# Edge projection with 64 rows in alternating array halves, and inverse roots of the node stage by ScalarE's square root

### Which function is being tuned?

```python
xn = layernorm(x)
# edge convolution (gnn)
msg  = relu(xn[src] + edge_attr_64 @ We + be)          # 100000 x 256, edge_attr has 64 columns
aggr = segment_sum(msg, dst, num_segments=6250)
h    = relu(relu((xn + aggr) @ W1 + b1) @ W2 + b2) + xn
gnn  = layernorm(h) * gamma + beta
# nodes
x = x + gnn + mix(xn)
x = x + experts_by_attention(layernorm(x))              # 131072 more edges
```

### What was edited?

Three things change together. The bias of the edge projection is added to the rows ahead of the gather: a second array `xb_dram` holds `xn + be`, made in the first stage by GpSimd (three quarters) and VectorE (the last one), and the gather reads it. The projection therefore has 64 rows, not 65; its blocks lie in partitions 0 to 63 and 64 to 127 in turn, and successive products use the two halves of the array and two PSUM banks. In the node stage the bias `gb2` is added by TensorE (a product with a matrix whose first row is one), and the inverse root of the variance is ScalarE's square root, a reciprocal and one step of Newton in place of a start from the bits and three steps. VectorE's order is kept; ScalarE takes the roots ahead of the normalizations.

```diff
 norm_and_indices:
+        xb = sb("xb", [P, 2, Q + 1, D])
+        be = sb("be", [P, D])
 sync:
                     sp.dma_start(M["xn_dram"][a * P:b * P, :].rearrange("(t p) d -> p t d", p=P), xn[:, a:b, :]).then_inc(s_out, 16)
+                    sp.wait_ge(s_xb, q + 1)
+                    sp.dma_start(M["xb_dram"][a * P:b * P, :].rearrange("(t p) d -> p t d", p=P), xb[:, q % 2, 0:b - a, :]).then_inc(s_xo[q % 2], 16)
                 sp.wait_ge(s_out, 64)
+                for b in range(2):
+                    sp.wait_ge(s_xo[b], 32)
 scalar:
+                act.dma_start(be[:, :], A["be"].partition_broadcast(P)).then_inc(s_be, 16)
 gpsimd:
+                pool.wait_ge(s_be, 16)
+                for q in range(3):
+                    a, b = quarter(q)
+                    pool.wait_ge(s_xn, q + 1)
+                    if q >= 2:
+                        pool.wait_ge(s_xo[q % 2], 16)
+                    nc.gpsimd.tensor_tensor(xb[:, q % 2, 0:b - a, :], xn[:, a:b, :], be[:, None, :].broadcast_to([P, b - a, D]), ALU.add).then_inc(s_xb, 1)
 vector:
+                dve.wait_ge(s_be, 16)
+                dve.wait_ge(s_xo[1], 16)
+                a, b = quarter(3)
+                dve.wait_ge(s_xb, 3)
+                nc.vector.tensor_tensor(xb[:, 1, 0:b - a, :], xn[:, a:b, :], be[:, None, :].broadcast_to([P, b - a, D]), ALU.add).then_inc(s_xb, 1)

 conv_and_mixer:
-        we = sb("we", [ED + 1, D])
+        we = sb("we", [2 * ED, D])
-        eaT = sb("eaT", [ED + 1, 2, B, W1E])
+        eaT = sb("eaT", [2 * ED, 2, 2, HB // 2, W1E])
 sync, load_ea:
-                        sp.wait_ge(s_e, 2 * (k - 2) + 2)
-                    sp.dma_start(eaT[0:ED, k % 2, :, :].rearrange("c b e -> c (b e)"),
-                                 A["eaT"][:, k * (B * W1E):(k + 1) * (B * W1E)]).then_inc(s_ea[k % 2], 16)
+                        sp.wait_ge(s_e, 4 * (k - 2) + 4)
+                    half = A["eaT"][:, k * (B * W1E):(k + 1) * (B * W1E)].rearrange("c (x r n) -> c x r n", x=2, r=2)
+                    for r in range(2):
+                        sp.dma_start(eaT[r * ED:(r + 1) * ED, k % 2, :, :, :].rearrange("c x j e -> c x (j e)"), half[:, :, r, :]).then_inc(s_ea[k % 2], 16)
 gpsimd, gather:
-                        pool.indirect_dma_start(xg[:, k % NB, b, :], None, M["xn_dram"],
+                        pool.indirect_dma_start(xg[:, k % NB, b, :], None, M["xb_dram"],
 tensor, project:
-                    for b in range(HB):
-                        t = pe.matmul(ps_e[x][:, b * D:(b + 1) * D], eaT[:, k % 2, x * HB + b, :], we[:, :], start=True, stop=True)
-                    t.then_inc(s_e, 1)
+                    for j in range(HB // 2):
+                        for r in range(2):
+                            b = r * (HB // 2) + j
+                            t = pe.matmul(ps_e[x][:, b * D:(b + 1) * D], eaT[r * ED:(r + 1) * ED, k % 2, x, j, :], we[r * ED:(r + 1) * ED, :], start=True, stop=True)
+                            if j == HB // 2 - 1:
+                                t.then_inc(s_e, 1)
 vector, add_rows:
-                    dve.wait_ge(s_e, 2 * k + x + 1)
+                    dve.wait_ge(s_e, 4 * k + 2 * x + 2)

 nodes:
 tensor, fall:
-                        pe.wait_ge(s_gr, i)
+                        pe.wait_ge(s_hg, i)
                     for t in range(tiles(i)):
+                        pe.matmul(ps_n[:, t, :], pick[:, :], gb2[:, :], start=True, stop=False)
                         for k in range(KD):
-                            m = pe.matmul(ps_n[:, t, :], g1[:, b, k, t * P:(t + 1) * P], gw2[:, k, :], start=(k == 0), stop=(k == KD - 1))
+                            m = pe.matmul(ps_n[:, t, :], g1[:, b, k, t * P:(t + 1) * P], gw2[:, k, :], start=False, stop=(k == KD - 1))
 scalar:
+                def roots(n, i):
+                    b, T = i % 2, tiles(i)
+                    act.wait_ge(s_mv[n], i + 1)
+                    nc.scalar.activation(sd[:, n, b, 0:T], mv[:, n, b, 0:T, 1], ACT.Sqrt, bias=M["eps"][:, 0:1]).then_inc(s_sd[n], 1)
...
                     if i + 1 <= NG:
                         rise(i + 1)
+                    if i <= NG:
+                        roots(0, i)
+                    if 0 <= i - 1 <= NG:
+                        roots(1, i - 1)
                     if i <= NG:
                         normal(i)
 vector, root:
-                    rsqrt(nc, d, rs[:, n, b, 0:T], mv[:, n, 0:T, 1], rt[:, n, 0:T], ri[:, n, 0:T], s_rt[n])
+                    r, v, t = sd[:, n, b, 0:T], mv[:, n, b, 0:T, 1], rt[:, n, 0:T]
+                    dve.wait_ge(s_sd[n], i + 1)
+                    d.done(nc.vector.tensor_scalar(v, v, EPS, -0.5, ALU.add, ALU.mult))
+                    d.done(nc.vector.reciprocal(r, r))
+                    d.last()
+                    d.done(nc.vector.tensor_tensor(t, r, r, ALU.mult))
+                    d.last()
+                    d.done(nc.vector.tensor_tensor(t, t, v, ALU.mult))
+                    d.last()
+                    nc.vector.scalar_tensor_tensor(rs[:, n, b, 0:T], t, 1.5, r, ALU.add, ALU.mult).then_inc(s_rt[n], 1)
 vector, fallen:
-                    nc.vector.tensor_tensor(hg[:, b, 0:T, :], ps_n[:, 0:T, :], gb2[:, None, :].broadcast_to([P, T, D]), ALU.add).then_inc(s_gr, 1)
                     dve.wait_ge(s_xl[b], 16 * (i // 2 + 1))
-                    dve.wait_ge(s_gr, i + 1)
-                    nc.vector.scalar_tensor_tensor(hg[:, b, 0:T, :], hg[:, b, 0:T, :], 0.0, xl[:, b, 0:T, :], ALU.max, ALU.add).then_inc(s_hg, 1)
+                    nc.vector.scalar_tensor_tensor(hg[:, b, 0:T, :], ps_n[:, 0:T, :], 0.0, xl[:, b, 0:T, :], ALU.max, ALU.add).then_inc(s_hg, 1)
```

More of the change, by code:

```diff
@@ L109, in build @@
         M["xn_dram"] = dram("xn_dram", [NP, D])
+        M["xb_dram"] = dram("xb_dram", [NP, D])
         M["om_dram"] = dram("om_dram", [P, NT, D])
@@ L166, in norm_and_indices @@
         x_sb = xn
+        Q = (NT - 1) // 4
+        xb = sb("xb", [P, 2, Q + 1, D])
+        be = sb("be", [P, D])
         bst = sb("bst", [P, NT, 6])
@@ L186, in norm_and_indices @@
         s_out = sem("s_out")
+        s_be = sem("s_be")
+        s_xb = sem("s_xb")
+        s_xo = [sem(f"s_xo{b}") for b in range(2)]
         s_id = sem("s_id")
@@ L191, in norm_and_indices @@
         order = ["src1", "dst1"]
-        Q = (NT - 1) // 4
         def quarter(q):
@@ L688, in unit @@
                         sp.dma_start(M["order"].rearrange("(p c) o -> p (c o)", p=P), key[:, 0, :].bitcast(I32)).then_inc(s_put, 16)
-                sp.dma_start(we[0:ED, :], A["We"]).then_inc(s_w, 16)
-                sp.dma_start(we[ED:ED + 1, :], mm(A["be"], 1)).then_inc(s_w, 16)
+                for r in range(2):
+                    sp.dma_start(we[r * ED:(r + 1) * ED, :], A["We"]).then_inc(s_w, 16)
                 load_ea(0)
@@ L740, in project @@
                     if x == 0:
-                        pe.wait_ge(s_ea[k % 2], 16 * (k // 2 + 1))
+                        pe.wait_ge(s_ea[k % 2], 32 * (k // 2 + 1))
                     if k:
                         pe.wait_ge(s_sum, 2 * (k - 1) + x + 1)
-                    for b in range(HB):
-                        t = pe.matmul(ps_e[x][:, b * D:(b + 1) * D], eaT[:, k % 2, x * HB + b, :], we[:, :], start=True, stop=True)
-                    t.then_inc(s_e, 1)
+                    for j in range(HB // 2):
+                        for r in range(2):
+                            b = r * (HB // 2) + j
+                            t = pe.matmul(ps_e[x][:, b * D:(b + 1) * D], eaT[r * ED:(r + 1) * ED, k % 2, x, j, :], we[r * ED:(r + 1) * ED, :], start=True, stop=True)
+                            if j == HB // 2 - 1:
+                                t.then_inc(s_e, 1)
                 def add_up(k, x):
@@ L897, in _ @@
                 pe.wait_ge(s_w, 32)
-                pe.wait_ge(s_pre, 3)
                 for x in range(2):
@@ L1030, in _ @@
                 c.done(nc.vector.memset(far[:, :], 0.0))
-                c.done(nc.vector.memset(eaT[ED:ED + 1, :, :, :], 1.0))
                 nc.vector.memset(zer[:, :], 0.0).then_inc(s_blocks, 1)
@@ L1749, in nodes @@
         bst = sb("bst2", [P, 2, G, 6])
-        mv = sb("mv2", [P, 2, G, 2])
+        mv = sb("mv2", [P, 2, 2, G, 2])
         rs = sb("rs2", [P, 2, 2, G])
+        sd = sb("sd2", [P, 2, 2, G])
+        pick = sb("pick", [P, P])
         nm = sb("nm2", [P, 2, 2, G])
         rt = sb("rt2", [P, 2, G])
-        ri = sb("ri2", [P, 2, G], I32)
         ha = sb("ha", [P, 2, G, 2, HC])
@@ L1769, in nodes @@
         s_go = sem("s_go_n")
-        s_gr = sem("s_gr_n")
         s_hg = sem("s_hg_n")
+        s_pick = sem("s_pick_n")
+        s_mv = [sem(f"s_mv_n{n}") for n in range(2)]
+        s_sd = [sem(f"s_sd_n{n}") for n in range(2)]
         s_rt = [sem(f"s_rt_n{n}") for n in range(2)]
@@ L1891, in _ @@
                 pe.wait_ge(s_w, 16 * 9)
+                pe.wait_ge(s_pick, 2)
                 for i in range(NG + 4):
@@ L1959, in moments @@
                     for t in range(T):
```

(19 more changed lines are left out.)

### Where does the old version spend its time?

How to read it: one execution, slowest core, us unless ns; L and a number is a source line. 1 busy time by engine, 2 the same in 40 slices (tenths; PEclk the granted TensorE clock), 3 DMA queues, 4 the chain that set the end, 5 groups by cost and what they waited for, 6 DMA issues and landing times. The chain is left out here.

```text
span 3080.6 us, 32206 instructions
## 1 busy us (share of the span) xinstructions
PE 2336.2 (76%) x10462; PEld 1765.9 (57%) x10462; DVE 1584.3 (51%) x3177; ACT 756.0 (25%) x1226; POOL 1712.7 (56%) x1686
## 2 busy tenths in 40 slices
PE   2788898999999899999976749999999992000008
PEld 2566787677777777777754536666666671000006
DVE  6776555556555545564549953433433431002994
ACT  1222333233333222333313322121121110000015
POOL 0534565555555555655524427777777777776411
PEclk9788999999999999999997759999999996555559
DMA  6643446533433333433323233322222222112637
GB/s 200 199 122 103 124 130 213 166 111 110 118 103 111 112 94 105 114 108 95 92 87 100 85 72 69 58 51 52 58 52 51 58 52 31 17 17 39 194 96 309
DMA packets 246450, 314.05 MB, mean 102 GB/s; under 512 B 96867, under 2 KB 194809, under 8 KB 245275
## 3 DMA queue, kind: packets, MB, share of 16 engines
q0 software_dynamic: 68416, 133.35, 18.3%
q1 hardware_dynamic: 133482, 138.19, 14.7%
q10 hardware_dynamic: 44400, 40.56, 4.2%
HBM read 241.05 MB, written 70.90 MB: 101 GB/s over the span
## 5 line engine op out<-in xcount | busy, mean ns | idle before, releaser
L720 POOL DMA_INDIRECT c_xg<-xn_dram,src x784 | 802.1, 1023 | 669.9 <-PE ps_a L756 444.7
L2108 POOL DMA_INDIRECT er<-row_dram,gi x784 | 741.9, 946 | 240.6 <-issue 219.0
L745 PE MATMUL ps_e<-c_we,c_eaT 65*128 65x256 f32 x1568 | 410.8, 409 | 105.2 <-DVE c_xg L1075 100.3
L745 PEld LDWEIGHTS ps_e<-c_we,c_eaT 65*128 65x128 f32 x1568 | 308.0, 203 | 185.6 <-issue 143.0
L2504 PE MATMUL ps_c<-eo,shift 128*128 128x256 f32 x294 | 68.2, 389 | 441.5 <-ACT shift L2468 437.8
L756 PE MATMUL ps_a<-c_xg,c_inwin 128*128 128x256 f32 x1568 | 388.2, 392 | 0.0
L2163 PE MATMUL ps_em<-zT_all,ew 128*128 128x512 f32 (+1 forms) x832 | 351.6, 575 | 26.3 <-DMA eb_r<-in_eb 25.9
L2182 PE MATMUL ps_en<-ew,hid 128*128 128x256 f32 x1568 | 347.0, 379 | 0.6 <-DVE deg L2298 0.6
L756 PEld LDWEIGHTS ps_a<-c_xg,c_inwin 128*128 128x128 f32 x1568 | 306.9, 199 | 66.0 <-issue 24.7
L2182 PEld LDWEIGHTS ps_en<-ew,hid 128*128 128x128 f32 x1568 | 297.5, 190 | 61.0 <-issue 23.2
L2504 PEld LDWEIGHTS ps_c<-eo,shift 128*128 128x128 f32 x294 | 56.0, 194 | 453.4 <-issue 446.0
(11 more groups left out here) (287 smaller groups left out, 2790.2 us busy)
## 6 DMA issues: line engine op xcount, KB each, us to landing
c_eaT<-in_eaT SPq DMA_DIRECT2D x98, 256.0 KB, 4.0
eo_dram<-eo ACTq DMA_DIRECT2D x48, 512.0 KB, 3.0
eo<-eo_dram SPq DMA_DIRECT2D x8, 2048.0 KB, 12.6
c_xg<-xn_dram,src POOLq DMA_INDIRECT x784
er<-row_dram,gi POOLq DMA_INDIRECT x784
c_xl<-xn_dram SPq DMA_DIRECT2D x24, 512.0 KB, 4.7
c_xm<-xm_dram SPq DMA_DIRECT2D x24, 512.0 KB, 4.3
erow<-c_none ACTq DMA_DIRECT2D x1, 10240.0 KB, 46.0
```

The costliest lines, as they stand in the source:

```text
L720: pool.indirect_dma_start(xg[:, k % NB, b, :], None, M["xn_dram"], bass.IndirectOffsetOnAxis(ap=M["src1"][:, k * B + b:k * B + b + 1], axi ...
L745: t = pe.matmul(ps_e[x][:, b * D:(b + 1) * D], eaT[:, k % 2, x * HB + b, :], we[:, :], start=True, stop=True)
L2108: pool.indirect_dma_start(er[:, r, b, :], None, M["row_dram"], bass.IndirectOffsetOnAxis(ap=gi[:, r, b:b + 1], axis=0)).then_inc(s_get[r], 16)
```

### How fast was the old version?

| | |
|---|---|
| median of 3 runs | 3090.12 us (3083.9 to 3092.37) |
| profiled execution | 3082.35 us, span 3080.6 us |
| granted TensorE clock, mean | 0.874 |
| busy: PE / PEld | 2336.2 us (76%) / 1765.9 us (57%) |
| busy: DVE / ACT / POOL | 1584.3 (51%) / 756.0 (25%) / 1712.7 us (56%) |
| edge projection (L745) on PE | 410.8 us busy, 105.2 us idle before, 100.3 of it ended by DVE c_xg |
| gather of source rows (L720) on POOL | 802.1 us busy, 784 instructions |

### Faster or slower?

Change in run time: -4.3%.

The changed kernel takes 2952.99 us (median of 8 runs, 2950.47 to 2955.67), the kernel before in the same comparison 3085.83 us (median of 8): a ratio of 0.957, 95% interval 0.9555 to 0.9586. The profiled executions have spans of 3080.6 and 2951.6 us, 129.0 us apart.

What follows compares the result with a forecast made beforehand. The prediction took TensorE to bound the edge stage and VectorE the node stage. Its terms summed as 3090 − 100 − 38 + 12 = 2964 us, range 2890 to 3050.

Steps and rivals of the forecast that it cites:

- -100 for the edge stage: Edge stage: two blocks at once save TensorE 167 us, less losses to array changes and waits for VectorE; 100 us remain.
- -38 for the nodes: Node stage: bias addition and cheaper roots save 3.4 us a group, taken as 2.9 us × 13 = 38 us.
- +12 for the first stage: First stage: GpSimd adds three quarters in series to 67 us, VectorE's follows; edge stage starts some 12 us later.
- eight records at about 0.21 us, two at once, 0.85 us x 196 = 167 us: Edge projection: half a step takes TensorE 1.89 us; halving it saves about 0.85 us in each of 196, 167 us.
- more to waits for VectorE: Edge stage: part of the 167 us lost to waits that already end most of the projection's idle time; not sized separately.
- The prediction's case against the change: Halves do not overlap, array changes cost 0.1 us each (39 us), table swaps eat node gain: about 3140 us; slower 0.05.
- the two roots: Node stage: each root's 2.45 us becomes five instructions, about 0.9 us, plus a ScalarE round trip, about 0.45 us; 1.1 saved.
- The bias addition: Node stage: VectorE's 1.22 us a group goes, TensorE doing it in four more products a group.
- the swaps in each group: Node stage, in the slower case: the square root swaps ScalarE's table each group, eating the node gain.

### Why was the prediction right, and where it was not?

**Main cause.** The kernel became 133 us faster (3085.83 to 2952.99 us, ratio 0.957) because the edge stage, bounded by TensorE, runs two projections at once in the two halves of the array. With everything else of the change kept and all blocks put in the lower half, the kernel took 3130.61 us, 178 us more than the changed kernel, and the eight records of half a step (a float32 product makes two) started one by one, 216 ns apart, 1615 ns from first to last where the changed kernel has 758 ns. The edge stage went from 1510.7 us before to 1393.1 us.

**The total.** 2964 us were forecast, 2953 measured. The three terms were -100 for the edge stage, -38 for the nodes and +12 for the first stage; the traces show -117.6, -37.2 and +22.7 us, and +3.1 us behind them. Two terms were off by 11 and 18 us on opposite sides, so the sum is better than its parts. Part of that is luck: about 30 us of the edge stage's gain came from TensorE's clock, which the prediction did not count.

**The edge stage: halving right, the loss put in the wrong place.** The step "eight records at about 0.21 us, two at once, 0.85 us x 196 = 167 us" holds: the records start in pairs every 216 ns where they started singly, and with all blocks in the lower half TensorE had 164.0 us more work than in the changed kernel. (Work is busy time at full clock: what falls into the lower clock level, where a record takes twice as long, counts half.) The prediction then took off 67 us, some of it for changes between the whole array and its halves and "more to waits for VectorE". It is the other way round. With the lower half alone, where nothing overlaps, TensorE had 58.2 us more work than in the kernel before and the edge stage was 57.9 us longer, and its starts show why: about 0.28 us a half step lost on going in and out of the halved array, 55 us in 196 half steps. (The prediction's case against the change, in which the halves do not overlap, priced these changes at 39 us.) TensorE's idle time rose by 18 us, and its waits for VectorE, which the prediction read off the 100 us of idle time ahead of the projection, by 9 us of that, from 100.3 to 109.4. That they rose so little because VectorE works through its own list of pieces is argued, not shown.

The prediction has no term for the clock. The edge stage ran 176.1 us at the lower of TensorE's two clock levels before and 123.3 us after, which is worth 29.9 us of TensorE's busy time. The four parts give the stage's 117.6 us: 164.0 for the overlap, less 58.2 for the changes of the array, less 18 of idle time, and 29.9 from the clock. Without the last, by estimate, the stage would have gained 88 us and the kernel would have taken about 2983 us. The time at the lower level was 123 to 142 us in every profiled execution in which halves overlapped and 176 and 179 us in the two without; why is open.

The Trainium skill, "TensorEngine Tiling (Array Packing)", Key Properties, states that changing the tiling mode drains TensorE, while the tiles of one mode run independently. The trace agrees in that the halves overlap and that time is lost at each change, and puts 0.28 us on each pair of changes here.

**What was not needed: the turns.** With both blocks of one half in a row the kernel took 2952.54 us, the same. In all 196 half steps of that run the signal of the lower half's last product, which is second of four in the program, came on one of the last two records to start. Two halves behave as two streams, within this half step at least, and blocks in different halves are what counts, not their order.

The Trainium skill, "TensorE: Matmul & The Clock Gate", The mechanism, has it that products start and end strictly in the program's order. Here the measurement decides against it for products in different halves. The changed kernel is safe on that because VectorE waits for a signal from each half.

**The nodes: the size right, its parts less so.** The forecast was a period shorter by 2.9 us, 38 us in 13 groups. The stage shrank by 37.2 us, and with the old node stage put back alone the kernel took 2992.82 us, 39.8 us more. Over the ten groups from the third on the period went from 16.6 to 13.4 us. Of the two roots, each priced at 1.1 us saved, the second saved 1.2 us and the first only 0.3 where no stall falls into them, because ScalarE comes late to the first (in one group VectorE waited 1.33 us for it, not 0.45). The bias addition was worth its 1.2 to 1.3 us. Stalls of small VectorE instructions, which the prediction did not price, added up to 36.5 us in the stage before and 25.1 us after, 0.9 us a group; about 0.5 us a group went back to waits for TensorE. ScalarE loaded its table for the square root once in the whole stage (1.3 us), so the swaps in each group that the prediction held against the change did not come.

**The first stage: the mis-sized term.** It was priced at 12 us by GpSimd's additions in a row (to 67 us) and VectorE's last quarter behind them, and it measured 22.7 us: the third addition ended at 73.6 us and the last store was issued at 81.5 us. Two things were left out. The larger one is that the stores double in a stage that the DMA engines already filled: their share was 0.95 from 45.25 to 57 us in the kernel before, at 312 GB/s, so another 6.4 MB are 6.4 / 0.312 = 20.5 us by estimate. With all additions on VectorE, done at 72 us, the edge stage still began at 86.5 us, 18.4 us later than in the kernel before, with the DMA engines full. The smaller one is that GpSimd's addition keeps VectorE from normalizing: 12 tiles took 10.37 us beside it and 3.96 us without; taking it away moved the edge stage's start from 90.75 to 86.5 us.

**Why it is not settled further.** The stall of VectorE beside GpSimd and the stores act on the same stretch, so 4.25 us is what the one is worth with the other present; the stage with single stores beside GpSimd's additions was not tried. Blocks of both halves in one PSUM bank were not tried either, so what the two banks are worth is open. That TensorE's lost time around a change of the array is a drain is what the Trainium skill states; the runs show its length and its place.

### What carries over to other kernels?

Where TensorE bounds a stage and its products have 64 rows or fewer, cutting a 65th row to put blocks in both halves of the array can halve them, but each excursion into the halved array cost about 0.28 us here, so gather as many such products as possible between two changes. Blocks in one half alone only lose: their records came every 216 ns as on the whole array, and the excursions made the edge stage 57.9 us longer than before. Price a new array written to DRAM by the DMA share of the stretch it is written in, not only by the arithmetic that makes it. Compare busy times of TensorE at the same granted clock: a mean that rose from 0.94 to 0.96 was 30 us here. Idle time ahead of a group is not by itself a sign that it will swallow a gain: ask what the engine waited for does in the meantime.

### What did the runs show of the hardware that was not expected?

Products in the lower and upper half start out of the program's order: with the order lower, lower, upper, upper, the records started in pairs 13 ns apart, every 216 ns behind the first, as if each half had its own queue. The change between the whole array and a half cost about 0.09 us in, 0.1 us behind the first record and 0.09 us out. And 64 rows in one half alone run at the same 216 ns a record as 65 rows on the whole array.
